# Another order of the steps ahead of the first attention step, on four engines

**Trace summary.** How to read it: one execution, slowest core, us unless ns; L and a number is a source line. 1 busy time by engine, 2 the same in 40 slices (tenths; PEclk the granted TensorE clock), 3 DMA queues, 4 the chain that set the end, 5 groups by cost and what they waited for, 6 DMA issues and landing times.

```text
span 234.1 us, 3529 instructions; the slowest of 8 cores (229.7 to 234.1 us)
## 1 busy us (share of the span) xinstructions
PE 223.8 (96%) x1016; PEld 167.1 (71%) x1016; DVE 175.4 (75%) x305; ACT 150.4 (64%) x428; POOL 148.3 (63%) x154
## 2 busy tenths in 40 slices
PE   7499989999999999999999999999999999999995
PEld 4276776888676858877878776777677767678663
DVE  1475899946959896898799899979994587383422
ACT  3555965686865867776765865594668968464440
POOL 1055979935976876662978799589658999410000
PEclk9889999999999999999999999999999999999999
DMA  6999610730050000000999999966999870000001
GB/s 97 314 150 352 217 45 5 222 90 0 3 169 11 0 3 0 0 0 20 279 278 263 152 161 169 180 188 81 162 153 206 194 123 7 0 0 3 0 1 45
DMA packets 6914, 25.41 MB, mean 109 GB/s; under 512 B 1392, under 2 KB 2032, under 8 KB 4976
## 3 DMA queue, kind: packets, MB, share of 16 engines
q1 hardware_dynamic: 5744, 16.54, 24.4%
q0 software_dynamic: 1152, 8.65, 23.6%
HBM read 33.58 MB, written 0.26 MB: 145 GB/s over the span
## 4 chain that ended last, share of the span: by engine, by line
PE 81%; DVE 6%; DMA 5%; SPq 3%; issue 2%; POOL 1%; ACT 1%; DVEq 0%; ACTq 0%; POOLq 0%
PE banks L507 7%; PE banks L511 7%; PE banks L514 7%; PE banks L498 6%; DMA xres<-in_x 5%; PE banks L574 5%; PE banks L646 4%; PE banks L682 4%; PE banks L630 4%; PE banks L647 4%; PE banks L603 4%; PE banks L599 4%; PE banks L601 4%; PE banks L785 4%; PE banks L545 3%
## 5 line engine op out<-in xcount | busy, mean ns | idle before, releaser
L1171 POOL TENSOR_TENSOR work<-work_plain,work 128x512 fp32r<-128x512 f32 x48 | 61.6, 1294 | 19.6 <-ACT work L990 13.5
L987 ACT ACTIVATE work_plain<-banks 128x512 f32<-128x512 f32 x48 | 28.9, 601 | 26.3 <-DVE banks L1395 23.6
L1322 DVE TENSOR_REDUCE mx<-banks 128x1 f32<-128x512 f32 (+1 forms) x48 | 31.7, 684 | 5.0 <-PE banks L574 5.0
L990 ACT ACTIVATE work<-banks 128x512 fp32r<-128x512 f32 x48 | 28.9, 603 | 0.0
L1104 POOL TENSOR_TENSOR work_plain<-work_plain 128x512 f32<-128x512 f32 x16 | 23.6, 1477 | 7.4 <-issue 5.1
L1388 DVE TENSOR_TENSOR banks<-banks,work_plain 128x512 f32<-128x512 f32 x39 | 27.0, 691 | 1.5 <-ACT work_plain L987 1.2
L507 PE MATMUL banks<-work 128*128 128x512 f32 x92 | 26.7, 407 | 0.5 <-ACT work L862 0.5
L511 PE MATMUL banks<-work 128*128 128x512 f32 x92 | 25.2, 390 | 0.0
L514 PE MATMUL banks<-work 128*128 128x512 f32 x92 | 25.1, 390 | 0.0
L1095 POOL TENSOR_TENSOR rr<-sse,mhalf 128x4 f32<-128x4 f32 x16 | 17.9, 1123 | 10.6 <-ACT sse L908 10.6
L905 ACT ACTIVATE work_plain<-banks 128x128 f32<-128x128 f32 x64 | 17.0, 291 | 11.8 <-PE banks L498 7.2
(11 more groups left out here) (167 smaller groups left out, 495.8 us busy)
## 6 DMA issues: line engine op xcount, KB each, us to landing
kv<-in_wexp POOLq DMA_DIRECT2D x5, 1088.0 KB, 17.2
work_plain<-in_wq SPq DMA_DIRECT2D x4, 1024.0 KB, 9.0
work_plain<-in_wo SPq DMA_DIRECT2D x4, 1024.0 KB, 11.9
q_plain<-in_ctxt SPq DMA_DIRECT2D x8, 256.0 KB, 3.1
work_plain<-in_sw SPq DMA_DIRECT2D x1, 1536.0 KB, 12.5
work<-in_wexp POOLq DMA_DIRECT2D x1, 1088.0 KB, 15.6
kv_plain<-in_wk SPq DMA_DIRECT2D x4, 256.0 KB, 7.2
kv_plain<-in_wv SPq DMA_DIRECT2D x4, 256.0 KB, 6.7
```

The source lines that it names most:

```text
L987: act.activation(p[:, s % RING], ps_s[s % RING], ACT.Exp, scale=SCALE).then_inc(p_done, 1)
L990: act.activation(ph[:, s % RING], ps_s[s % RING], ACT.Exp, scale=SCALE).then_inc(ph_done, 1)
L1171: pool.tensor_tensor(pl[:, s % RING], p[:, s % RING], ph[:, s % RING].bitcast(F32), ALU.subtract)\
L1322: dve.tensor_reduce(mx[:, g % 2, heads[0]:heads[1], c:c + 1].rearrange("p h a -> p (h a)"), ps_m[max_bank(j)][:, 0:count * n].rearrange("p ...
```

**Old kernel.**

- time, median of 3 runs: 235.7 us
- span of the profiled execution, slowest core: 234.1 us
- spans of the 8 cores: 229.7 to 234.1 us
- TensorE busy: 223.8 us (96%)
- VectorE busy: 175.4 us (75%)
- ScalarE busy: 150.4 us (64%)
- GpSimd busy: 148.3 us (63%)

**Computes.**

```python
q = (draft_hidden @ Wq.T).reshape(bsz, draft_len, H, HD)          # H=16, HD=128
q = _rms_norm(q, q_norm_w).transpose(0, 2, 1, 3)
kv_in = jnp.concatenate([context_hidden, draft_hidden], axis=1)   # 1024 + 512 rows of 512
k = (kv_in @ Wk.T).reshape(bsz, total_len, KVH, HD)               # KVH=4
v = (kv_in @ Wv.T).reshape(bsz, total_len, KVH, HD).transpose(0, 2, 1, 3)
k = _rms_norm(k, k_norm_w).transpose(0, 2, 1, 3)
q = _rope(q, draft_position_ids)
k = _rope(k, full_position_ids)
...
scores = jnp.einsum('bhqd,bhkd->bhqk', q, k) * SCALE
probs = jax.nn.softmax(scores, axis=-1)
attn = jnp.einsum('bhqk,bhkd->bhqd', probs, v)
...
x = x + attn @ Wo.T
x = x + ffn(layernorm(x))                                          # top 2 of 8 experts, and a shared one
```

**Patch.** The four step lists (TensorE, ScalarE, GpSimd, VectorE) are written in another order. Each step occurs as often as before, with the same operands and waits; no step moves to another engine, and the code behind the lists is the same.

```diff
--- before.py
+++ after.py
@@ -708,18 +708,18 @@
 
                 for step, *what in (
                     (project, "k", 1), (project, "v", 0), (project, "v", 1), (turn_x, 0), (project, "k", 2),
-                    (project, "k", 3), (project, "v", 2), (turn_x, 1), (turn, "k", 0), (turn, "k", 1),
-                    (project, "v", 3), (project, "q", 0), (project, "v", 4), (project, "k", 4), (project, "k", 5),
-                    (project, "v", 5), (project, "k", 6), (turn, "k", 2), (project, "k", 7), (turn, "k", 3),
-                    (turn, "q", 0), (project, "v", 6), (project, "q", 1), (project, "k", 8), (turn, "k", 4),
-                    (turn, "k", 5), (maxima, 0, 0), (project, "v", 7), (maxima, 0, 1), (project, "q", 2),
-                    (turn, "k", 6), (turn_x, 2), (maxima, 0, 2), (project, "v", 8), (maxima, 0, 3), (turn, "k", 7),
-                    (project, "k", 9), (maxima, 0, 4), (turn_x, 3), (turn, "q", 1), (turn, "k", 8),
-                    (project, "q", 3), (maxima, 0, 5), (project, "k", 10), (turn, "q", 2), (maxima, 0, 6),
-                    (project, "k", 11), (project, "v", 9), (turn, "k", 9), (maxima, 0, 7), (project, "v", 10, 0, 2),
-                    (turn, "q", 3), (project, "v", 10, 2, 4), (turn, "k", 10), (maxima, 0, 8),
-                    (project, "v", 11, 0, 2), (turn, "k", 11), (maxima, 0, 9), (scores, 0), (maxima, 0, 10),
-                    (maxima, 0, 11), (scores, 1), (scores, 2), (project, "v", 11, 2, 3),
+                    (turn, "k", 0), (project, "k", 3), (project, "v", 2), (project, "v", 3), (project, "q", 0),
+                    (turn, "k", 1), (project, "v", 4), (turn, "k", 2), (project, "k", 4), (project, "k", 5),
+                    (turn, "k", 3), (turn_x, 1), (project, "v", 5), (project, "k", 6), (turn, "q", 0),
+                    (project, "k", 7), (turn, "k", 4), (project, "v", 6), (maxima, 0, 0), (project, "q", 1),
+                    (maxima, 0, 1), (turn, "k", 5), (project, "k", 8), (maxima, 0, 2), (project, "v", 7),
+                    (turn, "k", 6), (maxima, 0, 3), (project, "q", 2), (turn, "k", 7), (turn_x, 2), (project, "v", 8),
+                    (project, "k", 9), (turn, "q", 1), (turn_x, 3), (project, "q", 3), (turn, "k", 8), (maxima, 0, 4),
+                    (turn, "q", 2), (project, "k", 10), (project, "k", 11), (maxima, 0, 5), (turn, "k", 9),
+                    (project, "v", 9), (turn, "q", 3), (maxima, 0, 6), (project, "v", 10, 0, 2), (turn, "k", 10),
+                    (maxima, 0, 7), (project, "v", 10, 2, 4), (maxima, 0, 8), (scores, 0), (turn, "k", 11),
+                    (maxima, 0, 9), (scores, 1), (maxima, 0, 10), (scores, 2), (maxima, 0, 11),
+                    (project, "v", 11, 0, 2), (project, "v", 11, 2, 3),
                 ):
                     step(*what)
 
@@ -953,21 +953,22 @@
                 for step, *what in (
                     (high, 0), (key_weights_high, 0), (key_weights_high, 1), (key_weights_high, 2),
                     (key_weights_high, 3), (high, 1), (value_weights_high, 0), (value_weights_high, 1),
-                    (value_weights_high, 2), (value_weights_high, 3), (squares, "k", 0), (sines, 0),
+                    (value_weights_high, 2), (sines, 0), (value_weights_high, 3), (squares, "k", 0),
                     (squares, "k", 1), (normed, "k", 0), (high, 2), (normed, "k", 1), (value_high, 0), (high, 3),
-                    (value_high, 1), (high, 4), (squares, "k", 2), (squares, "k", 3), (normed, "k", 2), (sines, 1),
-                    (value_high, 2), (normed, "k", 3), (high, 5), (turned_high, "k", 0), (turned_high, "k", 1),
-                    (value_high, 3), (squares, "q", 0), (value_high, 4), (normed, "q", 0), (high, 6),
-                    (squares, "k", 4), (sines, 2), (normed, "k", 4), (squares, "k", 5), (value_high, 5), (high, 7),
-                    (squares, "k", 6), (turned_high, "k", 2), (normed, "k", 5), (squares, "k", 7),
-                    (turned_high, "k", 3), (turned_high, "q", 0), (normed, "k", 6), (high, 8), (value_high, 6),
-                    (normed, "k", 7), (squares, "q", 1), (turned_high, "k", 4), (squares, "k", 8), (normed, "q", 1),
-                    (high, 9), (value_high, 7), (turned_high, "k", 5), (squares, "q", 2), (turned_high, "k", 6),
-                    (normed, "k", 8), (high, 10), (turned_high, "k", 7), (normed, "q", 2), (value_high, 8),
-                    (squares, "k", 9), (turned_high, "q", 1), (turned_high, "k", 8), (normed, "k", 9),
-                    (squares, "q", 3), (high, 11), (squares, "k", 10), (normed, "q", 3), (turned_high, "q", 2),
-                    (normed, "k", 10), (squares, "k", 11), (turned_high, "k", 9), (normed, "k", 11), (value_high, 9),
-                    (turned_high, "q", 3), (value_high, 10), (turned_high, "k", 10), (turned_high, "k", 11),
+                    (sines, 1), (value_high, 1), (high, 4), (squares, "k", 2), (turned_high, "k", 0),
+                    (normed, "k", 2), (squares, "k", 3), (value_high, 2), (normed, "k", 3), (squares, "q", 0),
+                    (high, 5), (value_high, 3), (value_high, 4), (normed, "q", 0), (turned_high, "k", 1),
+                    (squares, "k", 4), (turned_high, "k", 2), (high, 6), (turned_high, "k", 3), (normed, "k", 4),
+                    (sines, 2), (high, 7), (squares, "k", 5), (value_high, 5), (squares, "k", 6),
+                    (turned_high, "q", 0), (normed, "k", 5), (high, 8), (turned_high, "k", 4), (squares, "k", 7),
+                    (high, 9), (value_high, 6), (normed, "k", 6), (normed, "k", 7), (squares, "q", 1),
+                    (normed, "q", 1), (turned_high, "k", 5), (squares, "k", 8), (value_high, 7),
+                    (turned_high, "k", 6), (normed, "k", 8), (high, 10), (turned_high, "k", 7), (squares, "q", 2),
+                    (value_high, 8), (normed, "q", 2), (squares, "k", 9), (turned_high, "q", 1), (high, 11),
+                    (normed, "k", 9), (squares, "q", 3), (turned_high, "k", 8), (turned_high, "q", 2),
+                    (normed, "q", 3), (squares, "k", 10), (squares, "k", 11), (normed, "k", 10),
+                    (turned_high, "k", 9), (normed, "k", 11), (value_high, 9), (turned_high, "q", 3),
+                    (turned_high, "k", 10), (turned_high, "k", 11), (value_high, 10),
                 ):
                     step(*what)
 
@@ -1143,16 +1144,16 @@
                 pool.wait_ge(nw_rot, 4)
 
                 for step, *what in (
-                    (value_weights_low, 1), (value_weights_low, 3), (rms, "k", 0), (rsqrt, 0), (rms, "k", 1),
-                    (key_tables, 0), (direct, "k", 0), (key_tables, 1), (rsqrt, 1), (direct, "k", 1), (rms, "k", 2),
-                    (rms, "k", 3), (rsqrt, 2), (key_tables, 2), (direct, "k", 2), (key_tables, 3), (query_tables,),
-                    (key_tables, 4), (direct, "k", 3), (rms, "q", 0), (key_tables, 5), (rms, "k", 4), (rms, "k", 5),
-                    (direct, "q", 0), (rms, "k", 6), (rsqrt, 3), (direct, "k", 4), (rms, "k", 7), (direct, "k", 5),
-                    (key_tables, 6), (key_tables, 7), (rms, "q", 1), (direct, "k", 6), (direct, "k", 7),
-                    (rms, "k", 8), (key_tables, 8), (direct, "q", 1), (rms, "q", 2), (key_tables, 9),
-                    (direct, "k", 8), (key_tables, 10), (rms, "k", 9), (direct, "q", 2), (direct, "k", 9),
-                    (rms, "q", 3), (key_tables, 11), (rms, "k", 10), (direct, "q", 3),
-                    (rms, "k", 11), (direct, "k", 10), (direct, "k", 11), (value_rest, 9), (value_rest, 10),
+                    (value_weights_low, 1), (value_weights_low, 3), (rms, "k", 0), (key_tables, 0), (rsqrt, 0),
+                    (rms, "k", 1), (key_tables, 1), (direct, "k", 0), (rms, "k", 2), (direct, "k", 1), (rms, "k", 3),
+                    (rsqrt, 1), (key_tables, 2), (key_tables, 3), (direct, "k", 2), (query_tables,), (rsqrt, 2),
+                    (rms, "q", 0), (key_tables, 4), (direct, "k", 3), (direct, "q", 0), (rms, "k", 4),
+                    (direct, "k", 4), (rms, "k", 5), (rms, "k", 6), (key_tables, 5), (rms, "k", 7), (direct, "k", 5),
+                    (key_tables, 6), (key_tables, 7), (direct, "k", 6), (rms, "q", 1), (direct, "k", 7),
+                    (direct, "q", 1), (rms, "k", 8), (key_tables, 8), (direct, "k", 8), (rsqrt, 3), (rms, "q", 2),
+                    (direct, "q", 2), (key_tables, 9), (rms, "k", 9), (direct, "k", 9), (rms, "q", 3),
+                    (key_tables, 10), (direct, "q", 3), (rms, "k", 10), (key_tables, 11), (rms, "k", 11),
+                    (direct, "k", 10), (direct, "k", 11), (value_rest, 9), (value_rest, 10),
                 ):
                     step(*what)
 
@@ -1338,29 +1339,28 @@
 
 
                 for step, *what in (
-                    (low, 0), (key_weights_low, 0), (key_weights_low, 1), (key_weights_low, 2), (key_weights_low, 3),
```

(44 more changed lines are left out.)

**Predicted.** TensorE was taken to set the pace, so an order could only remove or add its waits. Savings of 1.04 and 0.57 us less 0.5 us lost gave 1.1 us out of 235.7: 234.6 us, range 233.3 to 236.0 us.

**Effect.** The edit cost 1.6% of the run time.

The changed kernel took 239.34 us (median of 4 runs, 238.84 to 239.94) against 236.0 us for the kernel before, run beside it (median of 4 runs, 235.18 to 236.46): a ratio of 1.0155, 95% interval 1.0126 to 1.0185. It is 3.3 us slower; 234.6 us had been forecast.

What follows compares the result with a forecast made beforehand.

Steps and rivals of the forecast that it cites:

- two waits that go: TensorE's waits before the second transpose of x (1.04 us) and the third key projection (0.57 us), both claimed as saved.
- a delay of 0.5 us in the opening: First normalisation, now behind four angle steps and one rotation, claimed to end at 23.9 us instead of 23.4: 0.5 us lost.
- one later stretch: The stretch from 50 to 60 us: TensorE busy for all of 10.00 us, VectorE for 5.31.
- the second transpose of x: Moved some twenty microseconds later, behind key turns 0 to 3, its tile should long be ready: 1.04 us saved.
- the third key projection: Angles ahead of the own tile's statistics let ScalarE split the third tile earlier: 0.57 us saved.
- The end of the lists: New tail: first scores before the last key turn, less projection work covering the last joins; little expected either way.
- The way to a slower kernel: GpSimd's direct product of the second key tile behind the third's root delays turns: about 237.2 us; slower by over 0.5%: 0.13.

**Why the prediction was wrong.**

The forecast was 234.6 us, faster by 1.1 us; the kernel took 239.3 us, slower by 3.3 us (ratio 1.0155, 1.0126 to 1.0185).

**Main cause.** From the first matmul of the first query projection to the first shift matmul TensorE needs 69.4 us in the kernel before, on every core without a stop worth the name, and 74.1 us in the changed one. Two turns of 0.44 us were moved into that stretch; the other 3.8 us are new waits. 2.2 us of them are shown to come from three steps that were ready but stood, in a list worked off strictly in order, behind a step that was not: on VectorE the low splits of tiles 5 and 11 (the low parts that the third pass of a projection needs), and on ScalarE the squares of key 5. With only these three put ahead, the stretch fell to 71.9 us and the kernel was 0.6% slower than before (237.0 us) instead of 1.55%. Put ahead alone, the low split of tile 11 gave 0.7 us and the squares of key 5 gave 1.05 us; the low split of tile 5, put ahead as well and not alone, added the remaining 0.45 us. That engines do not pass over a waiting step is also what the Trainium skill says ("TensorE: Matmul & The Clock Gate", section "Architectural detail: the array is 16× 32×32, not 1× 128×128": "ACT/DVE are strict FIFO"); the trace agrees, with VectorE idle for 2.57 us at a low split while tile 5, two steps behind, had been ready for all of it.

**The step that failed** was to leave new waits out of the sum. The forecast held that TensorE sets the pace, as its matmuls stand back to back from about 35 us on, and then summed only two waits that go (1.04 and 0.57 us) and a delay of 0.5 us in the opening. That an order can add waits was granted, and a slower kernel of 237.2 us named with a chance of 0.13, but the sum held nothing for it; measured were 3.8 us. That TensorE was full said that its feeders had been in time with the old order. It said nothing of their margin. VectorE was idle for only 1.7 of the 30 us between 20 and 50 us on the profiled core of the kernel before, and for 7.9 us on that of the changed one:

```profile
20.00:50.00 30.00, 28.40 (x125) 21.67 (x124) 28.32 (x52) 21.18 (x87) 23.64 (x29) 1.00 0.44 143
```

```profile
20.00:50.00 30.00, 28.71 (x131) 21.93 (x130) 22.11 (x39) 18.52 (x72) 21.87 (x28) 1.00 0.28 87
```

(The busy time of each engine in that stretch, before and then changed: TensorE, its weight loads, VectorE, ScalarE, GpSimd.) The changed kernel's profiled core is the emptiest; over the cores VectorE is busy for 25.7 to 28.3 us of the stretch before and 22.1 to 24.8 us after. Counted from the start of the span, it had begun 68 to 70 instructions by 50 us before and 62 to 66 after. The forecast had looked at VectorE in one later stretch alone, where it is busy for 5.31 of 10 us.

**The waits that were to go** did go. On the profiled core the second transpose of x had cost 1.04 us and the third key projection 0.57 us; neither waits in the changed kernel. But on the eight cores of before the wait at the second transpose stood on five (0.81 to 1.87 us), that at the third key on two. Against this, the first normalisation of x, forecast to end 0.5 us later, ended 1.0 us later (medians of the cores; at 22.75 us on the profiled core, where 23.9 us had been forecast). Across the cores the first query projection started 1.4 us earlier (medians), 0.9 us of which was work put off: a gain of about 0.5 us instead of 1.1 us.

**The changed opening was not free.** With the changed order up to the first query projection and the order of before behind it the kernel took 237.0 us and the stretch 72.0 us, 1.7 us over its work. The forecast had charged the opening 0.5 us. TensorE waited 1.04 us at the turn of the first query, where the kernel before does not wait. GpSimd came to that query's root (its step `rms`) at 45.67 us instead of 43.77 us, and was already 2.2 us late at the root of key 3, for which it had waited for ScalarE. That this lateness makes the turn wait is argued from the trace and not shown by a run: with key 1's direct product and key 3's squares put ahead in that opening, GpSimd stood at another place and the wait stayed at 1.27 us.

**The end of the lists**, with the first scores before the last key turn, was expected to give little either way, and the trace shows no gap of over 0.3 us between weight loads there. The largest single gap stands some 9 us ahead of it, 1.66 us in the projection of key 11, which now follows key 10 directly, so that its low split is wanted sooner.

**The way to a slower kernel** that the forecast named was the right kind, at a place that did not pay: GpSimd's direct product of key 1 behind the root of key 2, and turns that wait. That place did hold VectorE for 1.89 us. But with it (and the squares of key 3) put ahead, the kernel took 240.0 us (1.7% over the kernel before, and 1.55% for the changed one), no better, as the product then ran beside key 0's join, which took 1.77 us instead of 0.69 us. The chance of 0.13 for slower was too low for a change that reorders four lists in step.

**What stays open:** the 1.6 us of waits that the three moves leave in the stretch, and the cause of the 1.7 us that the opening costs with the order of before. The two need not be the same: the former has its gaps between 85 and 96 us (0.35, 0.41, 0.81 and 0.41 us between weight loads on the slowest core, at maxima and turns), the latter at the first query's turn, near 59 us.

**What to carry to other kernels.**

A full engine shows that its feeders were in time, not that they had slack: before a reordering is costed, count the idle time of the feeders in the stretch that the order governs, and ask of each step that may wait which ready steps now stand behind it. Put such a step ahead one at a time, as a ready step can also be put ahead into a place where it slows another. After a reordering, compare the count of instructions that each engine has begun by one time: the engine that fell back is the one whose list to read first.

**What the runs showed of the hardware.**

VectorE's additions and subtractions with both inputs in SBUF were slowed by some of GpSimd's operations beside them, those with one input in PSUM were not. Groups of one form in the changed kernel, 20 to 110 us (busy us, mean ns | idle before):

```profile
L1268 DVE TENSOR_TENSOR work_plain<-work_plain 128x512 f32<-128x512 f32 x14 | 13.0, 935 | 4.0 <-POOL work_plain L1105 3.9
...
L1308 DVE TENSOR_TENSOR kv<-banks,kv 128x512 fp32r<-128x512 f32 x9 | 6.1, 682 | 0.1
```

The first is the join, the second the low split of a value tile. They have the same size. On the eight cores of the changed kernel those with an input in PSUM took 0.67 to 0.69 us in this stretch, whether GpSimd ran beside them or not; the join took 0.68 to 0.69 us alone and up to 1.76 us beside GpSimd's products and tables, and key 0's join took 1.77 us in the kernels in which key 1's product had been put ahead. Not every meeting slowed it: in the kernel before, the joins that met one of GpSimd's roots alone took 0.67 to 0.69 us. The Trainium skill, "SBUF — State Buffer", section "Who interferes with whom", says that a VectorE instruction with two SBUF inputs contends with a GpSimd instruction that reads SBUF; the trace agrees, 1.77 against 0.69 us. So a step that was ready, and put ahead for that, slowed the join that the first turn waits for.
